# One core's share of a perceiver block: last keys by groups of four pairs, scan layers without GpSimd, bias by VectorE, down weights inside the key stream

**Trace summary.** One profiled execution on the slowest core, in us unless ns is written; L12 is line 12 of the kernel. 1 busy time (PEld: TensorE's weight loads), 2 busy tenths in 40 slices (PEclk: granted clock), 3 DMA queues, 4 the chain that ended last, 5 costly groups with the idle time before them and its releaser, 6 DMA issues.

```text
span 289.6 us, 5625 instructions; the slowest of 8 cores (287.8 to 289.6 us)
## 1 busy us (share of the span) xinstructions
PE 259.1 (89%) x2254; PEld 174.8 (60%) x2254; DVE 128.9 (45%) x410; ACT 82.3 (28%) x211; POOL 41.1 (14%) x75
## 2 busy tenths in 40 slices
PE   0389999999999999998999999999999997399994
PEld 0368556565655566565666665565666886399551
DVE  0613134323443223342343653222345799829742
ACT  1103212221222211212211222321122466137451
POOL 6200000000000000000000130000004438604020
PEclk9998999999999999999999999999999999669999
DMA  6999999999999999999999999999999500000003
GB/s 143 319 330 336 307 350 337 342 349 335 341 325 340 334 344 335 335 341 340 347 340 344 332 334 341 327 343 342 311 335 251 175 2 0 0 2 0 2 1 145
DMA packets 12858, 75.68 MB, mean 261 GB/s; under 512 B 1696, under 2 KB 2080, under 8 KB 4896
## 3 DMA queue, kind: packets, MB, share of 16 engines
q1 hardware_dynamic: 12832, 75.32, 78.4%
HBM read 74.27 MB, written 1.05 MB: 260 GB/s over the span
## 4 chain that ended last, share of the span: by engine, by line
PE 45%; DMA 38%; DVE 11%; issue 2%; ACT 1%; POOL 1%; SPq 0%; DVEq 0%; ACTq 0%; POOLq 0%
DMA K<-ctx 35%; PE CT_PS L984 21%; PE S_PS L1006 4%; PE CTX_PS L1029 3%; DMA X<-x 3%; PE PT_PS L1018 2%; PE CT_PS L1072 1%; DVE K L655 1%; PE S_PS L1168 1%; PE C_PS L1011 1%; DVE K L661 1%; DVE OWT L523 1%; DVE STATS L445 1%; DVE K L628 1%; PE S_PS L1036 1%
## 5 line engine op out<-in xcount | busy, mean ns | idle before, releaser
L984 PE MATMUL CT_PS<-K,WKV 128*64 128x256 f32 x1024 | 125.3, 387 | 5.4 <-DMA K<-ctx 5.1
L984 PEld LDWEIGHTS CT_PS<-K,WKV 128*64 128x64 f32 x1024 | 71.8, 137 | 40.4 <-ACT CT L812 10.7
L485 DVE TENSOR_REDUCE NEGMAX<-S_PS 128x1 f32<-128x257 f32 x32 | 13.6, 426 | 113.0 <-PE S_PS L1006 113.0
L818 ACT ACTIVATE PR<-S_PS,NEGMAX 128x257 f32<-128x257 f32 x32 | 15.2, 476 | 86.2 <-DVE NEGMAX L485 86.2
L398 POOL COPY CT<-CTL 128x1 f32<-128x1 f32 x32 | 5.8, 183 | 182.6 <-PE C_PS L1012 169.9
L812 ACT COPY CT<-CT_PS 128x256 f32<-128x256 f32 x32 | 11.9, 373 | 60.1 <-PE CT_PS L984 60.1
L504 DVE COPY CTXH<-CTX_PS 64x32 f32<-64x32 f32 x128 | 24.1, 188 | 5.2 <-PE CTX_PS L1029 1.3
L1029 PE MATMUL CTX_PS<-PT,C 128*64 128x64 f32 (+1 forms) x384 | 22.8, 236 | 0.0
L1006 PE MATMUL S_PS<-CT,QB 128*128 128x257 f32 x64 | 22.5, 434 | 0.0
L1029 PEld LDWEIGHTS CTX_PS<-PT,C 128*64 128x64 f32 (+1 forms) x384 | 16.2, 134 | 9.3 <-issue 6.9
L488 DVE COPY C<-C_PS 128x384 f32<-128x384 f32 x32 | 17.5, 548 | 0.0
(11 more groups left out here) (248 smaller groups left out, 297.5 us busy)
## 6 DMA issues: line engine op xcount, KB each, us to landing
K<-ctx SPq DMA_DIRECT2D x62, 1024.0 KB, 25.8
K<-ctx SPq DMA_DIRECT2D x4, 512.0 KB, 26.2
X<-x SPq DMA_DIRECT2D x2, 512.0 KB, 7.0
out<-XN SPq DMA_DIRECT2D x4, 256.0 KB, 2.4
WA<-wa SPq DMA_DIRECT2D x1, 784.0 KB, 27.2
TAPB<-taps SPq DMA_DIRECT2D x1, 616.0 KB, 19.6
WQ<-wq SPq DMA_DIRECT2D x1, 512.0 KB, 8.8
WQK<-wqk SPq DMA_DIRECT2D x1, 512.0 KB, 9.8
```

The lines of the kernel that those rows point to most:

```text
L485: V.reduce_max(NEGMAX[:, i % 2:i % 2 + 1], S_PS[i % 2][:, 0:NKV], AX.X, negate=True).then_inc(max_made, 1)
L818: A.activation(PR[:, i % 2, :], S_PS[i % 2][:, 0:NKV], ACT.Exp, bias=NEGMAX[:, one], scale=1.0, accum_out=SUMS[:, one]).then_inc(exp_made, 1)
L984: last = mm(CT_PS[i % 2][c * LKV:(c + 1) * LKV, 0:KMAIN], WKV[:, e, :], K[:, i % SLOTS, e, c, :], start=e == 0, stop=e == EC - 1)
```

**Old kernel.**

| | before |
|---|---|
| time, median of 2 runs | 292.8 us (292.79 to 292.81) |
| the profiled execution's own time | 291.64 us |
| its span on the slowest core | 289.6 us |
| TensorE busy (matmuls) | 259.1 us, 89% |
| VectorE busy | 128.9 us, 45% |
| ScalarE busy | 82.3 us, 28% |
| GpSimd busy | 41.1 us, 14% |
| moved by DMA | 75.68 MB |
| chain that ended last | TensorE 45%, DMA 38%, VectorE 11% |
| the last scan weights (OWT) have landed | 228.1 us |
| first matmul of scan layer 0, first softplus step | 233.2 us, 235.6 us |
| first matmul of scan layer 1 | 258.0 us |

**Task.**

```python
x = x + xattn(layernorm(x), ctx_4096)      # x: (64, 32, 1024), ctx_4096: (64, 257, 1024), f32
x = x + attn(layernorm(x))
x = x + ffn(layernorm(x))

def xattn(Q, K):                           # 64 batches, 16 heads, 64 latent columns
    C_kv = K @ Wkv_d                       # (64, 257, 64)
    scores = einsum('bnhl,bkl->bhnk', ((Q @ Wq_d) @ W_qk).reshape(b, n, H, LKV), C_kv) / sqrt(LKV)
    attn = softmax(scores)
    return einsum('bhnk,bkhd->bnhd', attn, (C_kv @ Wv_u).reshape(b, nkv, H, HD)).reshape(b, n, -1)

def attn(x):                               # w_down: 1024 to 128, w_up: 128 to 1024
    xmid = gelu(x @ w_down.T + b_down)
    h = hydra(hydra(xmid))                 # two layers: projection, 7 taps, silu, two-way scan, norm, projection
    a = sigmoid(gate1)
    h = xmid + a * xmid + (1 - a) * h
    return x + (h @ w_up.T + b_up)         # the x here is the layernorm's output

def hydra(u):                              # DIN 256, DST 16, 4 heads of 64
    z, xBC, dt = split(u @ in_w.T)
    dt_fw, dt_bw = softplus(dt + dt_bias)  # one of each way
    xs, B, C = split(silu(causal_conv(xBC)))
    y = scan(xs, dt_fw, A, B, C) shifted + reversed scan shifted + xs * (xs @ fcD_w.T + D)
    yz = y * silu(z)
    return (yz * rsqrt(mean(yz ** 2) + 1e-5) * norm_w) @ out_w.T

def ffn(x):                                # 4 experts of rank 16, the top two of each row
    return sum over experts of gates * ((x @ A.T) @ B.T) * 4
```

**Change tried.** The last keys of all pairs are turned once (CLT). GpSimd keeps the last probability of each pair in a column (PL), and once in four pairs this is turned, spread by VectorE over the four pairs' columns and multiplied in two matmuls; the four pairs share a bank, and VectorE copies them together. WA is loaded behind pair 20, summed by GpSimd at pair 24 and centred by VectorE at pairs 29 and 30. GpSimd has no work in the layers; VectorE makes both groups' decays and products and adds the bias, ScalarE scales OWT and makes the second rows' sum. The softplus has 8 steps instead of 11. The bias products are eight matmuls with broadcast weights. Parts that only rename semaphores or banks are left out.

```diff
-SMALL_AFTER, VALUE_AFTER = 2, 2
+SMALL_AFTER, VALUE_AFTER, DOWN_AFTER = 2, 2, 20
...
+GROUP = 4
...
-SP_STEPS = 11
+SP_STEPS = 8
...
-UP_FIRST = 4
-BIAS_STEPS = EC.bit_length()
+WSUM_AT = 24
+CENTRE_AT = (29, 30)
...
-        C = sb("C", [P, 3, KC + 1, P])
+        C = sb("C", [P, 3, KC, P])
...
-        PT = sb("PT", [P, 2, KC + 1, P])
+        PT = sb("PT", [P, 2, KC, P])
...
+        CLT, PL, PD = sb("CLT", [PAIRS, P]), sb("PL", [P, PAIRS]), sb("PD", [PAIRS, 2, GROUP, QW])
...
+                if i == DOWN_AFTER:
+                    sp.dma_start(WA[:, :, :], d["wa"]).then_inc(down_w_loaded, 16)
...
-            sp.dma_start(WA[:, :, :], d["wa"]).then_inc(down_w_loaded, 16)
...
-            def add_bias(t):
-                pool.wait_ge(last_w_loaded, 16 * 3)
-                pool.wait_ge(base_step, t + 1)
-                pool.tensor_tensor(X[:, t, :], X[:, t, :], BUP[:, :], ALU.add).then_inc(base_step, 1)
...
-            def decays(y):
-                pool.wait_ge(ad_made, y + 1)
-                pool.tensor_tensor(DEC[:, 0, :, :, :], *decays_and_reach(0), ALU.mult).then_inc(dec_made[0], 1)
-            def bias_products():
-                pool.wait_ge(mid_w_loaded, 32)
-                pool.wait_ge(wn_made, 2)
-                pool.tensor_tensor(BIAS[:, :, :], WN[:, :, DM:], BUPC[:, :].unsqueeze(2).broadcast_to([P, EC, NOUT]), ALU.mult).then_inc(bias_step, 1)
...
+            def shifts(t):
+                pool.wait_ge(rstd_made, TILES + t + 1)
+                pool.tensor_scalar(SHIFT[:, 0:1], RSTD[:, 1, t:t + 1], 1.0, None, ALU.add)
+                pool.tensor_scalar(SHIFT[:, 1:2], MV[:, t, 0:1], RSTD[:, 1, t:t + 1], -1.0, ALU.mult, ALU.mult).then_inc(shift_made, 1)
+            def weight_sums():
+                n = EC // 2
...
-            def scaled_products(y):
-                pool.wait_ge(gm_made, y + 1)
-                pool.tensor_tensor(GH[:, 0, :, :, :], *sizes_and_products(0), ALU.mult).then_inc(gh_made[0], 1)
...
+            def keep_last(i):
+                pool.wait_ge(probs_made, i + 1)
+                pool.tensor_copy(PL[:, i:i + 1], PR[:, i % 2, KMAIN:NKV]).then_inc(pl_kept, 1)
+            for i in range(PAIRS + 1):
+                if i < PAIRS:
+                    put_last(i)
+                if i:
+                    keep_last(i - 1)
...
+                if i == WSUM_AT:
+                    weight_sums()
...
-            base(1)
-            for y in range(LAYERS):
-                decays(y)
-                scaled_products(y)
-                if y == 0:
-                    bias_products()
-                    for t in range(TILES):
-                        add_bias(t)
+            shifts(1)
...
+            def spread_lasts(g):
+                dve.wait_ge(plt_filled, g + 1)
+                wait(dve, group_filled, g)
+                shape = [PAIRS, 2, GROUP, QW]
+                V.tensor_tensor(PD[:, :, :, :], PT_PS[0:PAIRS, KMAIN:KMAIN + P].rearrange("p (a q) -> p a q", a=2).unsqueeze(2).broadcast_to(shape),
+                                IDENT[0:PAIRS, g * GROUP:(g + 1) * GROUP].unsqueeze(1).unsqueeze(3).broadcast_to(shape), ALU.mult).then_inc(pd_made, 1)
...
-                dve.wait_ge(ctx_filled, i + 1)
-                t, n = i // PT_PAIRS, i % PT_PAIRS
+                g, n = divmod(i, GROUP)
+                if n < GROUP - 1:
+                    return
+                dve.wait_ge(group_filled, g + 1)
+                t, at = divmod(2 * g * GROUP * NB, P)
                 for a in range(2):
-                    at = (2 * n + a) * NB
                     for odd in range(2):
-                        last = V.tensor_copy(CTXH[odd * LKV:(odd + 1) * LKV, t, :, at:at + NB],
-                                             CTX_PS[a * LKV:(a + 1) * LKV, 0:QW].rearrange("p (h o b) -> p h o b", o=2, b=NB)[:, :, odd, :])
+                        last = V.tensor_copy(
+                            CTXH[odd * LKV:(odd + 1) * LKV, t, :, at:at + 2 * GROUP * NB].rearrange("p h (j a b) -> p h j a b", a=2, b=NB)[:, :, :, a, :],
+                            CTX_PS[a * LKV:(a + 1) * LKV, 0:GROUP * QW].rearrange("p (j h o b) -> p h j o b", j=GROUP, o=2, b=NB)[:, :, :, odd, :])
...
+            def with_bias(t):
+                if t == 0:
+                    dve.wait_ge(last_w_loaded, 16 * 3)
+                dve.wait_ge(base_step, t + 1)
+                V.tensor_tensor(X[:, t, :], X[:, t, :], BUP[:, :], ALU.add).then_inc(x_added, 1)
...
+                if i > GROUP and (i - 1) % GROUP == 0:
+                    spread_lasts((i - 2) // GROUP)
...
+                if i in CENTRE_AT:
+                    centred(CENTRE_AT.index(i))
...
-            centred(0)
             for half in range(2):
                 add_up(1, half, S_PS[half])
-            centred(1)
             stats(1, 1)
-            dve.wait_ge(rstd_made, TILES + 2)
-            for half in range(2):
-                normalise(1, 1, half, xn2_made)
-            out_weights()
-            for k in range(FT):
...
-                    done = V.tensor_scalar(u, e, 1.0, None, ALU.add)
-                elif step == 9:
-                    dve.wait_ge(sp_ln, y + 1)
-                    done = V.tensor_tensor(f, ln, one, ALU.add)
+                    done = V.tensor_scalar(diff, e, 1.0, 1.0, ALU.add, ALU.subtract)
...
-                        done = V.tensor_scalar(diff, u, 1.0, None, ALU.subtract)
+                        V.scalar_tensor_tensor(kept, diff, 0.0, e, ALU.is_equal, ALU.mult)
+                        done = V.scalar_tensor_tensor(den, diff, 0.0, diff, ALU.is_equal, ALU.add)
                     elif step == 5:
-                        done = V.tensor_scalar(one, diff, 0.0, None, ALU.is_equal)
+                        done = V.reciprocal(r, den)
                     elif step == 6:
-                        done = V.tensor_tensor(den, diff, one, ALU.add)
+                        V.tensor_tensor(kept, kept, m, ALU.add)
+                        done = V.tensor_tensor(r, r, e, ALU.mult)
...
-                        done = V.reciprocal(r, den)
-                    elif step == 8:
-                        done = V.tensor_tensor(r, r, e, ALU.mult)
-                    elif step == 10:
-                        done = V.tensor_tensor(f, f, r, ALU.mult)
-                    elif step == 11:
-                        done = V.tensor_tensor(DT[:, :, :, :].rearrange("p g w h -> p (g w h)"), f, m, ALU.add)
+                        dve.wait_ge(sp_ln, y + 1)
+                        done = V.tensor_tensor(f, ln, r, ALU.mult)
+                    else:
+                        done = V.tensor_tensor(DT[:, :, :, :].rearrange("p g w h -> p (g w h)"), f, kept, ALU.add)
...
-                    if 1 < step < TAPS + 2:
+                    if 1 < step < SP_STEPS:
                         tap(y, step - 2)
                 log_decays(y)
-                decays(y)
+                tap(y, TAPS - 1)
+                for g in range(GROUPS):
+                    decays(y, g)
+                if y == 0:
+                    with_bias(0)
                 reaching_products(y)
-                scaled_products(y)
-                both_ways(y, 1)
-                skip_factors(y, 0)
-                skip_diagonals(y, 0)
-                skip_factors(y, 1)
-                both_ways(y, 0)
-                with_skip(y, 0)
-                skip_diagonals(y, 1)
-                kernel_of_steps(y, 0)
-                with_skip(y, 1)
-                kernel_of_steps(y, 1)
+                for g in range(GROUPS):
+                    scaled_products(y, g)
+                    both_ways(y, g)
+                    skip_factors(y, g)
+                    skip_diagonals(y, g)
+                    with_skip(y, g)
+                for g in range(GROUPS):
+                    kernel_of_steps(y, g)
                 for g in range(GROUPS):
                     gated(y, g)
                 if y == LAYERS - 1:
                     linear_part()
                 for g in range(GROUPS):
                     output(y, g)
+                if y == 0:
+                    with_bias(1)
...
-                A.activation(SP[:, 9, :], SP[:, 3, :], ACT.Ln).then_inc(sp_ln, 1)
+                act.wait_ge(sp_exp, y + 1)
+                A.activation(SP[:, 7, :], SP[:, 8, :], ACT.Ln, bias=1.0).then_inc(sp_ln, 1)
...
+                    act.wait_ge(scan_w_loaded, 64)
+                    for k in range(FT):
+                        last = A.activation(OWT[:, k, :], OWT[:, k, :], ACT.Copy, scale=small("normw", k))
+                    last.then_inc(owt_made, 1)
+                    act.wait_ge(shift_made, 1)
+                    A.activation(X[:, 1, :], X[:, 1, :], ACT.Identity, bias=SHIFT[:, 1:2], scale=SHIFT[:, 0:1]).then_inc(base_step, 1)
...
-                    tr(C_PS[:, c * P:(c + 1) * P], CT[:, i % 2, c * P:(c + 1) * P], IDENT)
-                tr(C_PS[0:1, KMAIN:KMAIN + P], CT[:, i % 2, KMAIN:NKV], IDENT).then_inc(c_filled, 1)
```

(105 more changed lines are left out.)

78 lines of the change are left out of this document (33 added, 45 removed).

**Estimate beforehand.** It took DMA at 335 GB/s to bound the key stream and put the gain in layer 0. Terms -5.8 -1.0 -2.2 -1.8 +1.8 +0.6 +0.7 = -7.7 us, taken as -7.3: 285.5 us, between 283.0 and 288.6.

**After the run.** Run time went down by 1.3%.

The changed kernel takes 288.75 us (median of 11 runs, 288.05 to 291.32) against 292.8 us (median of 10 runs, 291.73 to 293.78): a ratio of 0.9872, 95% interval 0.9845 to 0.99. It is faster by 1.3%, 4.05 us, where 7.3 us were forecast; the time lies 0.15 us above the forecast's range.

The account below looks back on a forecast made before the run.

Parts of the forecast that it names:

- Layer 0, forecast -8.5 us: First scan layer: where the gain was placed, through GpSimd's work leaving, moved up matmuls, OWT scaling and fewer softplus steps.
- the bias additions and products: Layer 0: GpSimd's two additions slow VectorE multiplications, 4.2 us on the chain; its bias products slow others, 1.6 us.
- the other sharing: Layer 0: GpSimd's own share of decays and products slows VectorE beside it, costing about 0.5 us in each layer.
- The up matmuls, the scaling of OWT and the shorter softplus: Layer 0: eight up matmuls into an idle stretch, 3.0 us with faster VectorE; scaling and three softplus steps leave, 1.8 us.
- the eight bias matmuls: Layer 0: the new bias matmuls on TensorE take 0.8 us back from the up matmuls' 3.0 us.
- The start of the layers, forecast +0.6 us: Stream's end to layer 0: most of 2.1 us added hides behind OWT's load and taps product; start 0.6 us later.
- The load ahead of the last keys: Key stream: 784 KB of down weights, now loaded before the last keys, make these about 2.4 us later.
- The last group's chain: After the stream: the last group's turn, spread and product add 0.7 us.
- The centring that leaves the seam: Between last keys and layer 0: centring of the down weights' sums moves out, giving 1.0 us back.
- Layer 1, forecast +0.2 us: Second scan layer: gates ahead of products cost 0.7 us; GpSimd's slowing of VectorE, about 0.5 us, leaves.
- the freed sharing: Layer 1: GpSimd's share of decays and products no longer slows VectorE, about 0.5 us in each layer.
- The rival of the forecast: Key stream: TensorE, with more gaps, gets a lower clock and falls behind DMA, about 300 us; slower given 0.04.

**Why the prediction was right in direction and too large.**

**The main cause of the outcome.** The kernel is faster because GpSimd no longer works beside VectorE in scan layer 0. In the kernel before, with that alone changed (decays, products and bias additions by VectorE, bias products by matmuls), layer 0 went from 25.04 to 19.96 us as the mean of the cores, and the whole from 292.8 to 287.84 us in the one execution measured; TensorE ended 4.8 us earlier, more than the 4.0 us of the whole change. With only the two bias additions moved, layer 0 took 21.66 us. So as means the additions are 3.4 us of it and the rest of GpSimd's work 1.7 us, net of what VectorE and TensorE took over. Part of both is TensorE's clock, which fell behind the waits that the slowed operations made: on cores whose clock stayed up in layer 0 it took 20.06 us (one core) with the additions moved and 19.49 us (four cores) with all moved, so the rest is 0.6 us by itself. The operations that stood at 2.55 and 2.56 us fell to 0.41 us when the additions left, and those at 1.15 us fell to 0.43 when the rest left.

The Trainium skill, page "SBUF — State Buffer", section "SBUF: two separate sides", gives the mechanism as a pair of ports that VectorE and GpSimd share, an exclusive lock held for the whole instruction, which concerns VectorE's instructions with two SBUF inputs against GpSimd's that read SBUF. The traces agree: in the kernel before, VectorE's product that reads PSUM took 0.42 us at 240.93 while GpSimd's decays ran from 240.37 for 1.55 us, and the product of two SBUF inputs behind it, at 241.38, took 1.08 us, where the same one takes 0.69 us in the changed kernel.

**The shortfall.** The terms of the forecast add up to -7.7 us (it then took -7.3), and TensorE's mean end moved by 4.0 us. Of the 3.7 us between them the start of the layers is 1.8, layer 0 0.85, layer 1 0.7 and the tail 0.25.

**Layer 0, forecast -8.5 us, measured -7.65.** The mechanism, GpSimd's work slowing VectorE's beside it, was right. That the sum came this near is in part luck, as two parts of it missed in opposite directions. GpSimd's work out of the layer, less what VectorE and TensorE take over for it, was forecast at 3.7 us (5.8 us for the bias additions and products and 0.5 for the other sharing, against 1.8 on VectorE and 0.8 for the bias matmuls); with that alone changed it gave 5.1. The up matmuls, the scaling of OWT and the shorter softplus were forecast at 4.8 us; all that the change does in layer 0 beyond that step, from 19.96 to 17.39 us, is 2.6. These weren't run one by one.

What the forecast left out of layer 0 is the granted clock. Behind TensorE's wait of 4.08 us for the slowed multiplications it stood at its lower level on all eight cores of the kernel before. The eight up matmuls that were priced at 1.97 us stood there; the other eight, ahead of the wait, took 1.08 us, and in the changed kernel all sixteen take 1.90. The timeline of core 2 before:

```profile
244.20 1.08 PE L1050 MATMUL PT_PS<-WN,K 128*128 128x69 f32 x8
249.36 0.27 PE L1243 MATMUL C_PS<-K 64*64 64x64 f32 x2 [4.08 <-DVE K L667]
```

and the windows view from 250 to 255 us (the number behind the brackets is the clock), of that core

```profile
250.00:255.00 5.00, 2.70 (x25) 2.58 (x26) 3.10 (x6) 0.88 (x3) 1.50 (x1) 0.50 0.00 0
```

and of core 7 with the two bias additions moved to VectorE:

```profile
250.00:255.00 5.00, 4.78 (x56) 4.39 (x55) 3.18 (x11) 2.23 (x8) 0.00 (x0) 1.00 0.01 3
```

With all of GpSimd's work moved, layer 0 took 21.1 us on the two cores whose clock fell in it and 19.49 us on four whose clock stayed up, so a fallen clock cost 1.6 us there. By these rows about as much of the 7.65 us is clock; that is an estimate. It came off with GpSimd's work, and it was booked in part as a price of the up matmuls.

One cost was put too small: the eight bias matmuls. VectorE has the next layer's first input ready at 253.07 us and the first projection starts at 254.40, since the bias matmuls hold TensorE from 252.66: 1.3 us, where 0.8 were put down. The timeline of the changed kernel, bias matmuls, output and projection:

```profile
252.66 1.90 PE L1082 MATMUL GEN_PS<-WN,BUPC 128*128 128x69 f32 x16
252.78 0.29 DVE L678 TENSOR_TENSOR U<-CTX_PS,K 128x128 f32<-128x128 f32 x1 [1.73 <-ACT K L934]
...
254.40 0.34 PE L1222 MATMUL PT_PS<-INW,U 128*128 128x8 f32 x2
```

**The start of the layers, forecast +0.6 us, measured +2.4.** This is the step that failed: "most of that 2.1 us hides behind the load of OWT, which lands when it did, and the taps product after it". The kernel before on the core that was read (core 2), the taps product, the reciprocal deviation behind it on GpSimd and the projection:

```profile
228.18 2.80 POOL L416 TENSOR_TENSOR TAPW<-TAPB,INW 128x1232 f32<-128x1232 f32 x1 [5.00 <-DMA OWT<-owt]
...
231.20 0.55 POOL L344 TENSOR_TENSOR RSTD<-VE,MHALF 128x1 f32<-128x1 f32 x1
...
233.28 0.34 PE L1190 MATMUL PT_PS<-INW,U 128*128 128x8 f32 x2
```

and on core 5 of the same execution:

```profile
225.04 2.81 POOL L416 TENSOR_TENSOR TAPW<-TAPB,INW 128x1232 f32<-128x1232 f32 x1 [3.15 <-DMA OWT<-owt]
...
228.26 0.19 POOL L349 TENSOR_TENSOR VE<-MV,EPSC 128x1 f32<-128x1 f32 x1 [0.41 <-DVE MV L450]
```

On core 2 the landing of OWT at 228.1 us set the start: the taps product behind it ended 1.4 us after VectorE's statistics. On core 5 OWT landed 3.1 us earlier, GpSimd was idle again when the statistics came, and the stream's end set the start. Of the other six cores the taps product was later than the statistics on two, by 0.5 and 0.2 us. In the changed kernel GpSimd waits for the statistics on all eight. The one slowest core was read as the rule; there was little to hide behind.

The terms themselves add up as forecast on cores whose clock held. The load ahead of the last keys: 1.8 us (their products ended at 219.77 us, and at 217.94 with only that load put back behind them; 2.4 forecast). The last group's chain (turn, spread, product, longer copies): 1.0 us (a seam of 14.21 us, and of 13.22 with each pair's own last key; 0.7 forecast). The centring that leaves the seam: -0.65 us (14.86 us with it in the seam, against 14.21; -1.0 forecast). That is 2.15 us, where the forecast had 2.1 and let 1.5 of it hide. Another 0.4 us is the lower clock in the seam of two cores (a mean seam of 14.58 for 14.21). The sizes of the three terms missed by up to 0.6 us, and it is luck that they cancel.

So this part of the change costs time. With both the load and the last keys put back the kernel took 285.50 to 287.52 us, and the mean span over all executions was 282.5 us against 285.1. With only the load put back it was 283.9, so the load's new place costs about 1.2 us by itself. With only the last keys put back it was 284.6, a difference that lies within the scatter of the changed kernel's executions (284.6 to 285.7 us as means over their cores); what the groups cost in the seam they may in part win back in the stream, and that is not settled.

**Layer 1, forecast +0.2 us, measured +0.9.** The timeline of the changed kernel, gates, products and what waits for them:

```profile
260.25 1.04 PE L1238 MATMUL CTX_PS<-U,INW 128*128 128x256 f32 x4
...
261.22 0.73 PE L1210 MATMUL CT_PS<-CP,BM 16*64 16x64 f32 x16
...
261.99 0.43 DVE L632 TENSOR_TENSOR K<-CT_PS,CONSTS 128x256 f32<-128x256 f32 x1 [0.92 <-PE CT_PS L1210]
```

VectorE waits 0.92 us for products that stand behind the gates. The forecast charged 0.7 us for that and took back 0.5 us for the freed sharing. With GpSimd alone taken out and the old order kept, layer 1 took 11.56 us, against 11.71 before and 12.63 in the changed kernel. There the freed sharing gave 0.15 us net of the decays and products that VectorE takes over, and the new order with the other edits costs 1.07. Which part of that is the gates' place wasn't run by itself; the wait in the trace is nearly as long.

**The slowest core.** The mean core gained 4.0 us in the profiled executions, the slowest 2.6 us. On two cores of eight the clock fell in the seam and the values' matmuls took 3.07 and 3.58 us for 2.05; one of them, core 0, also had the latest last keys (221.27 us, 219.77 as the mean). With the two waits ahead of them filled with matmuls they took 1.95 us on all eight, and the slowest core's end came 1.3 us earlier; the slowest span was 285.5 to 286.2 us in three of its four executions (287.4 in the fourth, on a core with a mean clock of 0.896), against 286.2 to 289.5 in the twelve of the changed kernel. By time this is not shown: 287.9 us, a ratio of 0.9859 (0.981 to 0.9908), against 0.9872 (0.9845 to 0.99) for the change.

The rival of the forecast, a lower clock in the whole stream and about 300 us, did not come: from 110 to 190 us the clock was 0.98, for 1.00 before.

**What to carry to other kernels.**

Work that is moved to GpSimd to relieve VectorE can cost VectorE more than it takes: here 5.0 us of additions, off the chain by themselves, held two multiplications that were on it, and all of GpSimd's work in the layers was worth less than nothing. A wait that this puts before TensorE can be paid twice, as the wait and as a lower clock behind it: here about 1.6 us more, and a price read from rows behind such a wait (1.97 us for 1.08) is too high for the kernel without it. A stage that waits for its loads is the place to put work into, not to take work out of, and a load put ahead of the last piece of such a stream delays its end by most of its transfer (1.8 us here, of 2.4 by its size). Before a delay is said to hide behind a gate, look at the gate on every core: here the slowest core of the execution had it by 1.4 us and five of eight not at all.

**What the runs showed that was not expected.**

- The granted clock fell on single cores for single stretches and with it the spans came apart. Before, all eight cores dipped at the same place in layer 0, where TensorE waited 4.1 us for the slowed VectorE, and all ended within 1.8 us; without that wait none dipped there, and cores dipped where shorter waits stood, two of eight in the seam and two others in the tail (17.9 and 18.2 us against 16.65), though all eight had the same waits there.
- The load of the down weights behind pair 20 made TensorE wait for keys near 150 us on all eight cores, 1.9 to 3.3 us. On four of them the sixteen matmuls behind the wait took 2.5 to 3.5 us instead of 1.95 (on core 0 2.53 us, with a clock of 0.83 from 150 to 155 us). With each pair's own last key these waits were 0.6 to 1.6 us and all eight cores kept 1.95 us; with the load behind the last keys the longest was 0.3 us.
- Taking GpSimd out of layer 0 gave 1.0 us more than the slowed operations and the moved work added up to. Cores of like clock show the added-up size (0.6 us for 0.7, between the kernel with the additions alone moved and that with all moved), and the rest is the clock: in layer 0 it fell on eight cores before, on seven with the additions moved and on two with all moved.
